# A mixture-of-experts kernel on eight cores: combine weights repeated from rows in SBUF instead of through an array in DRAM

## The chip, the cores and the metric

One Trainium2 chip, all 8 cores, each with its own four rows of the batch; no core talks to another. The metric is the device time of the slowest core in microseconds, the median over runs.

## What is computed

The reference takes x (32 x 250 x 128) and runs one audio layer. A convolution of the signs of x with the signs of a kernel (3 taps, 128 to 64 channels) and a normalisation give h (32 x 248 x 64). One attention block with layer norms is added to h. Then a mixture of eight experts with two chosen per token is added:

```python
gate_scores = jnp.einsum('bsd,ed->bse', x, Wg) + bg
topk_scores, topk_idx = jax.lax.top_k(gate_scores, K)              # K = 2
topk_probs = jax.nn.softmax(topk_scores, axis=-1)
combine = jnp.sum(topk_probs[..., None] * jax.nn.one_hot(topk_idx, E, dtype=x.dtype), axis=-2)
out = jnp.zeros_like(x)
for e in range(E):                                                 # E = 8
    h = jax.nn.relu(jnp.einsum('bsd,hd->bsh', x, W1[e]) + b1[e])   # 64 -> 256
    y = jnp.einsum('bsh,dh->bsd', h, W2[e]) + b2[e]                # 256 -> 64
    out = out + combine[..., e:e + 1] * y
```

`combine` is the array this document is about: eight weights per token, of which two are not zero.

## The kernel before

Each core has four rows of 248 tokens. The first half of the kernel (convolution, attention) works row by row. The mixture works in three steps s = 0, 1, 2 of 1, 2 and 1 rows, so N[s] = 248, 496 and 248 tokens; a row is two tiles of T = 124 tokens, NT[s] = 2, 4 and 2 tiles. Experts are taken in four pairs (PAIRS = 4): expert 2r works on partitions 0 to 63 and expert 2r + 1 on partitions 64 to 127. All experts are computed for all tokens, and the result of each pair is multiplied by its combine weight.

That weight is needed per token along the free dimension and the same on 64 partitions, since the 64 channels of an expert's result lie on partitions. The gate makes it with tokens on partitions. The way from one to the other, for each step:

- `combine(s)` (L907, vector engine) adds the two one-hot parts into `comb`, 124 partitions x (8 experts x NT tiles).
- `comb_T(s)` (L446, TensorE) transposes it in one instruction into PSUM, `cT`: 8 NT partitions (expert, tile) x 124 tokens.
- `comb_T_out(s)` (L603, ScalarE) copies it to SBUF and issues its write to the DRAM array `c_dram[s]`, 8 rows of N[s] tokens (L606).
- `combine_broadcast(s)` (L272, the sync engine SP) waits for that write and issues four transfers (L279): for pairs 0 and 1, then pairs 2 and 3, and of each the even and the odd experts, two rows of `c_dram` repeated over 64 partitions into `cbc` (128 x 4 pairs x N[s]). Two transfers make one half of `cbc`; the semaphore `combine_broadcast{s}_{i}` reaches 32 when half i is there.
- `weigh(i)` (L923, vector engine) waits for its half and computes (y + b2) x cbc from PSUM for step i // 4 and pair i % 4; the last pair of a step goes row by row in `weigh_last(b)` (L931). Sums of the four pairs, a transpose that adds the two partition halves (L495, L503, L512), the residual (L965 to L971) and the stores (L284, L621) follow.

The order on each engine is written out by hand at the end of each engine's function, and `BANKS` (L45) is a hand-made table of who uses which PSUM bank after whom: `wait_filled`, `wait_drained` and `free` wait until the name before in the same bank is done. Bank 1 holds ... `cT0 w1_19 w1_44 last0 cT2 w1_33 out0 last1 last2 out1`, so `cT2` can be transposed only after `weigh_last(0)` has emptied `last0`. On SP the three broadcasts stand behind all loads and ahead of the stores. `w1` is loaded by four transfers into 64 partitions each (L301), `w2` by one into 128 (L302).

Of the kernel before, what the change touches and what calls it, by code (L numbers as in the profile page):

```python
# [5 lines left out]
F32 = mybir.dt.float32  # L6
# [3 lines left out]
ALU = mybir.AluOpType  # L10
# [7 lines left out]
TAPS, C = 3, 64  # L18
SEQ = ROWS - TAPS + 1
E, HID = 8, 256  # L20
# [3 lines left out]
T = SEQ // NJ  # L24
STEP_ROWS = (1, 2, 1)
STEPS = len(STEP_ROWS)
ROWS_OF = [range(sum(STEP_ROWS[:s]), sum(STEP_ROWS[:s + 1])) for s in range(STEPS)]
STEP_OF = [s for s in range(STEPS) for _ in ROWS_OF[s]]
NT = [n * NJ for n in STEP_ROWS]
N = [n * T for n in NT]  # L30
CA = C + 1
PAIRS = E // 2
# [48 lines left out]
def audio_tower(nc, x, by_part, by_chan, by_row_in, table_rev, w1T, w2T, out):  # L81
    ctx = ExitStack()
    with ctx:
        def sb(name, shape, dt=F32):
            return ctx.enter_context(nc.sbuf_tensor(name, shape, dt))

        def sem(name):
            return ctx.enter_context(nc.semaphore(name))
# [3 lines left out]
        id_sb = part[:, P_ID:P_KQ]  # L92
# [71 lines left out]
        gt, oh1, oh2, c1, c2, m8 = (  # L164
            [sb(f"{nm}_{s}", [T, NT[s], E]) for s in range(STEPS)] for nm in ("gt", "oh1", "oh2", "c1", "c2", "m8"))
        i8 = [sb(f"i8_{s}", [T, NT[s], 8], U32) for s in range(STEPS)]
        md, me, ms, p1, p2 = ([sb(f"{nm}_{s}", [T, NT[s]]) for s in range(STEPS)] for nm in ("md", "me", "ms", "p1", "p2"))
        comb = [sb(f"comb{s}", [T, E, NT[s]]) for s in range(STEPS)]
        cT = [sb(f"cT{s}", [E * NT[s], T]) for s in range(STEPS)]
        cbc = [sb(f"cbc{s}", [128, PAIRS, N[s]]) for s in range(STEPS)]  # L170
        c_dram = [nc.dram_tensor(f"c_dram{s}", [E, N[s]], F32, kind="Internal").ap() for s in range(STEPS)]
        prod = [sb(f"prod{i}", [128, N[i // PAIRS]]) for i in range(STEPS * PAIRS)]
        total = [sb(f"total{b}", [128, SEQ]) for b in range(ROWS_OF[-1][0])]
        acc = [sb(f"acc{i}", [128, N[i // 2]]) for i in range(STEPS * 2)]
# [43 lines left out]
        s_oh = sem("gate_one_hot_ready")  # L218
        s_c12 = sem("gate_parts_ready")
        s_cmb = sem("combine_ready")  # L220
        s_cw = [sem(f"combine_written{s}") for s in range(STEPS)]
        s_cb = [[sem(f"combine_broadcast{s}_{i}") for i in range(2)] for s in range(STEPS)]
        s_acc = [sem(f"products_added{i}") for i in range(2 * STEPS)]
        s_total = [sem(f"last_pair_added{b}") for b in range(ROWS_OF[-1][0])]
# [5 lines left out]
        def product(name):  # L230

            return psum[USE[name][0]]

        def wait_filled(eng, name):

            bank, k = USE[name]
            eng.wait_ge(filled[bank], k)

        def wait_drained(eng, name):

            bank, k = USE[name]
            eng.wait_ge(drained[bank], k)

        def fills(ins, name):
            ins.then_inc(filled[USE[name][0]], 1)

        def drains(ins, name):
            ins.then_inc(drained[USE[name][0]], 1)

        def row_columns(b):  # L250

            first = (b - ROWS_OF[STEP_OF[b]][0]) * SEQ
            return slice(first, first + SEQ)
# [13 lines left out]
        @block.sync  # L267
        def _(sp):
            def load_x(b):
                sp.dma_start(x_in[:, b, :], x[:, b, :]).then_inc(s_x[b], 16)  # L270

            def combine_broadcast(s):  # L272

                sp.wait_ge(s_cw[s], 16)
                for i in range(2):
                    pairs = slice(i * PAIRS // 2, (i + 1) * PAIRS // 2)
                    for e2 in range(2):
                        src = c_dram[s].rearrange("(r e) n -> e r n", e=2)[e2, pairs]
                        sp.dma_start(cbc[s][C * e2:C * e2 + C, pairs, :], src.partition_broadcast(C)  # L279
                                     ).then_inc(s_cb[s][i], 16)  # L280

            def store(b):
                wait_drained(sp, f"out{b}")
                sp.dma_start(out_rows[b][0:HANKEL_ROWS], o_sb[b][0:HANKEL_ROWS]).then_inc(s_out, 16)  # L284

            sp.dma_start(chan[:], by_chan).then_inc(s_chan, 16)
            load_x(0)
            load_x(1)
            load_x(2)
            sp.dma_start(rowp[:], by_row_in.partition_broadcast(128)).then_inc(s_row, 16)  # L290
            load_x(3)
            for i, (lo, hi) in enumerate([(0, HANKEL_ROWS), (HANKEL_ROWS, T)]):
                first = table_rev[TABLE - 1 - 2 * MID + NJ * lo:TABLE - 2 * MID + NJ * lo]
                sp.dma_start(hankel[lo:hi, :], bass.AP(tensor=first.tensor, offset=first.offset,
                                                       ap=[[NJ, hi - lo], [1, HANKEL]])).then_inc(s_hank[i], 16)
            for i in range(W1_LOADS):
                pairs = slice(i * PAIRS // W1_LOADS, (i + 1) * PAIRS // W1_LOADS)
                for e2 in range(2):
                    src = w1T.rearrange("c (r e n) -> e c r n", r=PAIRS, e=2)[e2][:, pairs, :]
                    dst = w1_sb[C * e2:C * e2 + C, :, :].rearrange("p (r k) n -> p r (k n)", k=2)[:, pairs, :]  # L300
                    sp.dma_start(dst, src).then_inc(s_w1[i], 16)  # L301
            sp.dma_start(w2_sb[:], w2T).then_inc(s_w2, 16)  # L302
            combine_broadcast(0); combine_broadcast(1); combine_broadcast(2); store(0); store(2); store(1); store(3)
            sp.wait_ge(s_out, 2 * 16 * NB)


        @block.tensor
        def _(pe):
# [7 lines left out]
            def free(name, warm=0):  # L316


                bank, k = USE[name]
                if k > 1:  # L320
                    pe.wait_ge(drained[bank], k - 1)
                keep_busy(psum[bank], warm)
                return psum[bank]
# [122 lines left out]
            def comb_T(s, warm=0):  # L446
                ps = free(f"cT{s}", warm)
                pe.wait_ge(s_cmb, s + 1)
                fills(nc.tensor.transpose(ps[0:E * NT[s], 0:T], comb[s][:].rearrange("p e t -> p (e t)"),
                                          id_sb[0:T, 0:T]), f"cT{s}")  # L450

            def w1(m, warm=0):

# [71 lines left out]
            prob_T(5); scores(3); attend(2, warm=1); prob_T(6, warm=2); x_T(0); prob_T(7, warm=1); gate(0)  # L525
            attend(3); w1(2); w1(0); w1(4); x_T(1); w2(1); x_T(2); w1(6); w1(11); w1(13); gate(1); w1(12); x_T(3)
            comb_T(0); w2(0); w1(9); gate(2); w1(18); w1(22); comb_T(1); w1(10); w1(20); w2_last(0); w2(5); w2(2)
            comb_T(2); w1(14); w1(16); w1(8); w1(15); out_all(0); w2(4); w2_last(1); w2(9); w2(6); w2(8); w2_last(2)
            w2(10); w2_last(3); out_all(2); out_all(1); out_first(3); out_last(3)


        @block.scalar
        def _(act):
# [3 lines left out]
            def drain(name, dst, src):  # L537
                wait_filled(act, name)
                drains(nc.scalar.activation(dst, src, ACT.Copy), name)  # L539
# [61 lines left out]
                nc.scalar.activation(me[s][:], md[s][:], ACT.Exp).then_inc(s_ge, 1)  # L601

            def comb_T_out(s):  # L603
                drain(f"cT{s}", cT[s][:], product(f"cT{s}")[0:E * NT[s], 0:T])
                wait_drained(act, f"cT{s}")
                act.dma_start(c_dram[s].rearrange("e (t n) -> (e t) n", t=NT[s]), cT[s][:]).then_inc(s_cw[s], 16)  # L606

            def relu(n):

# [19 lines left out]
            centre_ffn(1); gate_exp(0); relu(4); centre_ffn(2); relu(0); relu(9); x_T_out(1); centre_ffn(3)  # L629
            x_T_out(2); relu(1); relu(13); relu(22); relu(26); relu(24); comb_T_out(0); gate_exp(1); x_T_out(3)  # L630
            relu(18); relu(37); gate_exp(2); relu(45); comb_T_out(1); relu(21); relu(41); comb_T_out(2); relu(28)
            relu(32); relu(16); relu(31)
            store_last(0); store_last(2); store_last(1); store_last(3)
# [49 lines left out]
        def _(dve):  # L683
# [222 lines left out]

            def combine(s):  # L907
                dve.wait_ge(s_c12, s + 1)
                nc.vector.tensor_tensor(comb[s][:].rearrange("p e t -> p t e"), c1[s][:], c2[s][:], ALU.add
                                        ).then_inc(s_cmb, 1)  # L910

            def relu(n):
# [10 lines left out]
            def weigh(i):  # L923

                s, pair = i // PAIRS, i % PAIRS
                dve.wait_ge(s_cb[s][pair // 2], 32)
                wait_filled(dve, f"y{i}")
                drains(nc.vector.scalar_tensor_tensor(prod[i][:], product(f"y{i}")[:, 0:N[s]], b2_sb[:, pair:pair + 1],  # L928
                                                      cbc[s][:, pair, :], ALU.add, ALU.mult), f"y{i}")

            def weigh_last(b):  # L931

                s, cols = STEP_OF[b], row_columns(b)
                dve.wait_ge(s_cb[s][1], 32)
                wait_filled(dve, f"last{b}")
                drains(nc.vector.scalar_tensor_tensor(prod[PAIRS * s + PAIRS - 1][:, cols], product(f"last{b}")[:, 0:SEQ],  # L936
                                                      b2_sb[:, PAIRS - 1:PAIRS], cbc[s][:, PAIRS - 1, cols],
                                                      ALU.add, ALU.mult), f"last{b}")
# [105 lines left out]
```

## Time and profile before

| | us |
|---|---|
| median of 3 runs | 65.66 (65.5 to 66.26) |
| the profiled execution, device time | 65.13 |
| its span, slowest core (5) | 63.3 |
| spans of the 8 cores | 61.9 to 63.3 |
| PE busy, of the span | 56.1 (89%) |
| DVE (VectorE) busy | 47.2 (75%) |
| ACT (ScalarE) busy | 31.4 (50%) |
| POOL (GpSimd) busy | 12.7 (20%) |

The profile is that of one execution, on its slowest core; the mean granted clock there was 0.990. The span runs from the first to the last instruction, and 1.8 us of the device time lie around it. PE is matmuls, PEld the loading of weights into TensorE, SPq and ACTq the issuing of transfers by SP and ScalarE. The chain that ended last is followed back from the last instruction, at each step to what released it. A busy PE is not PE at its peak, and idle time of an engine that is not the bottleneck costs nothing.

### The profile page before, as it was taken

How to read it: one execution, taken by the hardware profiler on the slowest of the kernel's cores; microseconds unless marked ns; L12 is line 12 of the kernel's file. 1: busy time of each engine (PE TensorE's matmuls, PEld its weight loads, DVE VectorE, ACT ScalarE, POOL GpSimd, SP SyncE). 2: the span in 40 equal slices, each digit the busy share in tenths (PEclk: the TensorE clock that was granted, in tenths of full speed). 3: DMA queues.
4: the chain of work that ended last, by engine and by line, in shares of the span. 5: the costliest groups of instructions: out<-in, count | busy, mean ns of one | idle time of the engine just before them, and what ended most of it. 6: DMA issues, size and time to landing. Idle time of an engine off the chain costs nothing.

```text
span 63.3 us, 1459 instructions; the slowest of 8 cores (61.9 to 63.3 us)
## 1 busy us (share of the span) xinstructions
PE 56.1 (89%) x431; PEld 37.1 (59%) x431; DVE 47.2 (75%) x228; ACT 31.4 (50%) x101; POOL 12.7 (20%) x25
## 2 busy tenths in 40 slices
PE   5999799799999989999999999997999999999000
PEld 3778688657688769966554665532643552658000
DVE  0095799949376998999799899985899767989200
ACT  2601372599999895499975577800485000000000
POOL 2030079650003538351200000000000000270000
PEclk9999999999999999999999999999999999999996
DMA  0788879100000000000000013320099898000310
GB/s 0 219 160 198 206 158 319 57 5 10 0 5 0 0 0 0 10 0 0 0 0 0 10 29 106 127 68 12 16 261 142 220 226 138 6 0 0 83 46 2
DMA packets 4269, 4.49 MB, mean 71 GB/s; under 512 B 633, under 2 KB 4134, under 8 KB 4262
## 3 DMA queue, kind: packets, MB, share of 16 engines
q1 hardware_dynamic: 3910, 4.13, 27.8%
q10 hardware_dynamic: 352, 0.27, 1.4%
q8 instruction: 4, 0.07, 0.4%
q14 instruction: 3, 0.02, 0.1%
HBM read 4.11 MB, written 0.29 MB: 69 GB/s over the span
## 4 chain that ended last, share of the span: by engine, by line
PE 36%; DMA 31%; DVE 12%; SPq 5%; issue 4%; ACT 3%; DVEq 0%
DMA cbc<-c_dram 15%; PE bank L463 10%; DMA c_dram<-cT 8%; DMA x_in<-in_x 8%; PE bank L419 7%; PE bank L477 5%; PE bank L401 4%; SPq L279 4%; PE bank L390 3%; PE bank L408 2%; DVE prod L936 2%; PE bank L314 2%; DVE prod L928 2%; DVE bn L747 2%; PE bank L392 1%
## 5 line engine op out<-in xcount | busy, mean ns | idle before, releaser
L463 PE MATMUL bank<-xT,w_sb 64*128 64x248 f32 (+1 forms) x96 | 15.2, 454 | 0.0
L615 ACT ACTIVATE hid<-bank,part 128x248 f32<-128x248 f32 (+1 forms) x26 | 12.7, 533 | 4.6 <-PE bank L463 4.5
L477 PE MATMUL bank<-hid,w_sb 128*64 128x248 f32 (+1 forms) x104 | 14.5, 425 | 0.1
L919 DVE TENSOR_SCALAR hid<-bank,part 128x248 f32<-128x248 f32 (+1 forms) x22 | 11.7, 561 | 0.8 <-PE bank L463 0.6
L641 POOL TENSOR_TENSOR rstd<-vin,half 124x2 f32<-124x2 f32 x12 | 8.4, 707 | 16.2 <-DVE vin L766 8.6
L477 PEld LDWEIGHTS bank<-hid,w_sb 128*64 128x64 f32 x104 | 7.0, 137 | 6.7 <-issue 2.5
L463 PEld LDWEIGHTS bank<-xT,w_sb 64*128 64x128 f32 x96 | 8.6, 186 | 3.3 <-issue 1.0
L314 PE MATMUL bank<-const-bfloat16-1.0 128*128 128x256 bf16 x46 | 8.6, 322 | 0.8 <-PEq L1037 0.8
L314 PEld LDWEIGHTS bank<-const-bfloat16-1.0 128*128 128x128 bf16 x46 | 5.2, 116 | 2.7 <-issue 1.1
L671 POOL TENSOR_TENSOR total<-acc,prod 128x248 f32<-128x248 f32 x2 | 1.5, 740 | 25.0 <-DVE acc L951 24.6
L928 DVE SCALAR_TENSOR_TENSOR prod<-bank,part,cbc 128x248 f32<-128x248 f32 (+1 forms) x9 | 5.0, 559 | 0.9 <-DMA cbc<-c_dram 0.4
L548 ACT ACTIVATE centred<-h,mv 124x64 f32<-124x64 f32 x16 | 4.8, 349 | 1.6 <-DVE mv L753 1.4
L802 DVE CUSTOM_DVE_ANT_1 s_sb<-bank,hankel 124x248 f32<-124x248 f32 x8 | 3.1, 414 | 2.0 <-PE bank L401 1.8
L419 PE MATMUL bank<-v,pT 124*124 124x128 f32 x32 | 4.5, 283 | 0.0
L585 ACT ACTIVATE prob<-s_sb,smin 124x248 f32<-124x248 f32 x8 | 4.0, 516 | 0.1
L419 PEld LDWEIGHTS bank<-v,pT 124*124 124x124 f32 x32 | 3.8, 186 | 0.5 <-ACT pT L539 0.4
L936 DVE SCALAR_TENSOR_TENSOR prod<-bank,part,cbc 128x248 f32<-128x248 f32 x4 | 1.9, 475 | 1.6 <-DMA cbc<-c_dram 1.5
L539 ACT ACTIVATE pT<-bank 124x248 f32<-124x248 f32 x8 | 2.8, 379 | 0.3 <-PE bank L408 0.2
L747 DVE BATCH_NORM_STATS2 bn<-h 124x6 f32<-124x64 f32 x16 | 2.7, 212 | 0.1
L401 PE MATMUL bank<-kk,zT 64*124 64x248 f32 x16 | 2.7, 418 | 0.1
L753 DVE BATCH_NORM_AGGREGATE mv<-bn 124x2 f32<-124x6 f32 x24 | 2.7, 160 | 0.1
L408 PE MATMUL bank<-part,prob 124*124 124x124 f32 x16 | 2.7, 269 | 0.0
(99 smaller groups left out, 74.9 us busy)
## 6 DMA issues: line engine op xcount, KB each, us to landing
cbc<-c_dram SPq DMA_DIRECT2D x8, 124.0 KB, 4.3
cbc<-c_dram SPq DMA_DIRECT2D x4, 248.0 KB, 5.1
w_sb<-in_w1T SPq DMA_DIRECT2D x4, 128.0 KB, 4.2
w_sb<-in_w2T SPq DMA_DIRECT2D x1, 512.0 KB, 5.1
x_in<-in_x SPq DMA_DIRECT2D x4, 125.0 KB, 4.9
out<-o SPq DMA_DIRECT2D x4, 56.0 KB
part<-in_by_part ACTq DMA_DIRECT2D x1, 206.0 KB, 2.9
rowp<-in_by_row SPq DMA_DIRECT2D x1, 116.5 KB, 5.3
```

The source lines that it names most:

```text
L314: nc.tensor.matmul(ps[:, 0:256], idle[:, 0:128], idle, start=True, stop=True)
L401: fills(nc.tensor.matmul(banks[j][0:T, 0:SEQ], zT[b][half_rows(j), :], kk[b][half_rows(j), :], start=True, stop=True), f"s{NJ * b + j}")
L408: last = nc.tensor.transpose(ps[0:T, k * T:(k + 1) * T], prob[i][:, k * T:(k + 1) * T], id_sb[0:T, 0:T])
L419: last = nc.tensor.matmul(ps[0:T, 2 * j * C:2 * (j + 1) * C], pT[b][:, k, j * T:(j + 1) * T], v[b][:, k, :], start=(k == 0), stop=(k == NJ ...
L463: last = nc.tensor.matmul(product(name)[:, cols], w1_sb[half_rows(e2), slot, :], xT[s][half_rows(e2), :], start=True, stop=True)
L477: last = nc.tensor.matmul(ps[C * e2:C * e2 + C, 0:cols.stop - cols.start], w2_sb[:, 2 * pair + e2, k, :], hid[2 * (SLOTS * s + slot) + e2] ...
L548: last = nc.scalar.activation(centred[i // 2][b][:, j, :], src[:, j, :], ACT.Identity, scale=-1.0, bias=mv[i][b][:, j, 0:1])
L585: nc.scalar.activation(prob[i][:], s_sb[i][:], ACT.Exp, bias=smin[i][:], scale=-1.0, accum_out=rsum[i // NJ][:, i % NJ:i % NJ + 1]).then_i ...
L615: last = nc.scalar.activation(hid[2 * (SLOTS * s + slot) + e2][:], product(name)[:, cols], ACT.Relu, bias=b1_sb[:, unit:unit + 1])
L641: nc.gpsimd.tensor_tensor(rstd[i][b][:], vin[i][b][:], half[:, 0:NJ], ALU.pow).then_inc(s_pow[i], 1)
L919: last = nc.vector.tensor_scalar(hid[2 * (SLOTS * s + slot) + e2][:], product(name)[:, cols], b1_sb[:, unit:unit + 1], 0.0, ALU.add, ALU.max)
L928: drains(nc.vector.scalar_tensor_tensor(prod[i][:], product(f"y{i}")[:, 0:N[s]], b2_sb[:, pair:pair + 1], cbc[s][:, pair, :], ALU.add, ALU ...
```

## The change

`comb` keeps tokens' tiles outside and experts inside. It is transposed tile by tile, each to 8 partitions x 124 columns side by side in the same PSUM bank, so `cT` becomes 8 partitions (experts) x N[s] tokens, and ScalarE copies that. `c_dram`, its write and its semaphore are gone. SP waits for the copy and issues eight transfers per step, one for each expert, whose source is the one row of `cT` repeated 64 times and whose destination is 64 partitions of `cbc`. Each half of `cbc` is now filled by four transfers, so the vector engine waits for 64.

```diff
-        comb = [sb(f"comb{s}", [T, E, NT[s]]) for s in range(STEPS)]
-        cT = [sb(f"cT{s}", [E * NT[s], T]) for s in range(STEPS)]
+        comb = [sb(f"comb{s}", [T, NT[s], E]) for s in range(STEPS)]
+        cT = [sb(f"cT{s}", [E, N[s]]) for s in range(STEPS)]
         cbc = [sb(f"cbc{s}", [128, PAIRS, N[s]]) for s in range(STEPS)]
-        c_dram = [nc.dram_tensor(f"c_dram{s}", [E, N[s]], F32, kind="Internal").ap() for s in range(STEPS)]
...
             def combine_broadcast(s):
 
-                sp.wait_ge(s_cw[s], 16)
-                for i in range(2):
-                    pairs = slice(i * PAIRS // 2, (i + 1) * PAIRS // 2)
-                    for e2 in range(2):
-                        src = c_dram[s].rearrange("(r e) n -> e r n", e=2)[e2, pairs]
-                        sp.dma_start(cbc[s][C * e2:C * e2 + C, pairs, :], src.partition_broadcast(C)
-                                     ).then_inc(s_cb[s][i], 16)
+                wait_drained(sp, f"cT{s}")
+                for e in range(E):
+                    rows = slice(C * (e % 2), C * (e % 2) + C)
+                    sp.dma_start(cbc[s][rows, e // 2, :], cT[s][e:e + 1, :].unsqueeze(1).broadcast_to([1, C, N[s]])).then_inc(s_cb[s][e // PAIRS], 16)
...
             def comb_T(s, warm=0):
                 ps = free(f"cT{s}", warm)
                 pe.wait_ge(s_cmb, s + 1)
-                fills(nc.tensor.transpose(ps[0:E * NT[s], 0:T], comb[s][:].rearrange("p e t -> p (e t)"),
-                                          id_sb[0:T, 0:T]), f"cT{s}")
+                for t in range(NT[s]):
+                    last = nc.tensor.transpose(ps[0:E, t * T:(t + 1) * T], comb[s][:, t, :], id_sb[0:T, 0:T])
+                fills(last, f"cT{s}")
...
             def comb_T_out(s):
-                drain(f"cT{s}", cT[s][:], product(f"cT{s}")[0:E * NT[s], 0:T])
-                wait_drained(act, f"cT{s}")
-                act.dma_start(c_dram[s].rearrange("e (t n) -> (e t) n", t=NT[s]), cT[s][:]).then_inc(s_cw[s], 16)
+                drain(f"cT{s}", cT[s][:], product(f"cT{s}")[0:E, 0:N[s]])
...
             def combine(s):
                 dve.wait_ge(s_c12, s + 1)
-                nc.vector.tensor_tensor(comb[s][:].rearrange("p e t -> p t e"), c1[s][:], c2[s][:], ALU.add
+                nc.vector.tensor_tensor(comb[s][:], c1[s][:], c2[s][:], ALU.add
                                         ).then_inc(s_cmb, 1)
...
             def weigh(i):
 
                 s, pair = i // PAIRS, i % PAIRS
-                dve.wait_ge(s_cb[s][pair // 2], 32)
+                dve.wait_ge(s_cb[s][pair // 2], 64)
...
-                dve.wait_ge(s_cb[s][1], 32)
+                dve.wait_ge(s_cb[s][1], 64)
```

The queue of SP, from the two last loads to the stores, before (-) and after (+); the line numbers of the changed kernel are a few lower throughout, and that alone makes rows differ for the loads and stores:

```order
-L301 DMA w_sb<-in_w1T 64x2x256 x4
-L302 DMA w_sb<-in_w2T 128x1024
-L279 DMA cbc<-c_dram 64x2x248 x4
-L279 DMA cbc<-c_dram 64x2x496 x4
-L279 DMA cbc<-c_dram 64x2x248 x4
-L284 DMA out<-o 112x128 x4
```

```order
+L296 DMA w_sb<-in_w1T 64x2x256 x4
+L297 DMA w_sb<-in_w2T 128x1024
+L275 DMA cbc<-cT 64x1x248 x8
+L275 DMA cbc<-cT 64x1x496 x8
+L275 DMA cbc<-cT 64x1x248 x8
+L279 DMA out<-o 112x128 x4
```

The broadcasts stand at the same place in the queue; each step has eight transfers of one row per partition instead of four of two.

TensorE around the last of the three transposes, in the kernel before (`hid` are the hidden units of an expert, bank1 here holds first `last0`, then `cT2`):

```order
L477 MATMUL bank0<-hid8,w2_sb 64x248 [waits bank7_drained,bank6_drained,w2_loaded,bank0_drained]
L477 MATMUL bank0<-hid9,w2_sb 64x248
L477 MATMUL bank0<-hid10,w2_sb 64x248 [waits bank6_drained,bank7_drained]
L477 MATMUL bank0<-hid11,w2_sb 64x248
L449 MATMUL bank1<-part,comb2 16x124 [waits combine_ready,bank1_drained]
```

And in the changed kernel:

```order
L473 MATMUL bank0<-hid8,w2_sb 64x248 [waits bank7_drained,bank6_drained,w2_loaded,bank0_drained]
L473 MATMUL bank0<-hid9,w2_sb 64x248
L473 MATMUL bank0<-hid10,w2_sb 64x248 [waits bank6_drained,bank7_drained]
L473 MATMUL bank0<-hid11,w2_sb 64x248
L445 MATMUL bank1<-part,comb2 8x124 [waits combine_ready,bank1_drained]
L445 MATMUL bank1<-part,comb2 8x124
```

Nothing moves; one transpose more stands there, and it waits for the same bank. On ScalarE the three issues of L606 are gone and nothing else moves; on the vector engine no instruction moves.

## Rows read from the trace of the kernel before

**Rows 1.** The page, part 4: shares of the chain by engine and line.

```profile
PE 36%; DMA 31%; DVE 12%; SPq 5%; issue 4%; ACT 3%; DVEq 0%
DMA cbc<-c_dram 15%; PE bank L463 10%; DMA c_dram<-cT 8%; DMA x_in<-in_x 8%; PE bank L419 7%; PE bank L477 5%; PE bank L401 4%; SPq L279 4%; PE bank L390 3%; PE bank L408 2%; DVE prod L936 2%; PE bank L314 2%; DVE prod L928 2%; DVE bn L747 
```

**Rows 2.** The chain in order of time: start us, us, what.

```profile
34.29 0.15 ACT cT L539
...
34.47 1.76 DMA c_dram<-cT
...
36.25 0.58 SPq L279
...
38.14 5.38 DMA cbc<-c_dram
...
44.68 3.36 DMA c_dram<-cT
...
48.67 4.31 DMA cbc<-c_dram
```

**Rows 3.** Instructions on tile cbc: their durations, waits, and issue to landing.

```profile
L279 SPq DMA_DIRECT2D cbc<-c_dram x12: 573/592/597, 36.2 to 49.9; - x12
...
  DMA cbc<-c_dram: 1.9, 3
...
DMA to landing us min/median/max: 3.0/4.4/6.2
```

**Rows 4.** Timeline: start, us, engine, line, operation, out<-in.

```profile
29.65 0.38 ACT L596 ACTIVATE xT<-bank 128x248 f32<-128x248 f32 x1
...
33.52 0.43 PE L429 MATMUL bank<-part,xn 124*128 124x124 f32 x2
33.62 0.68 ACT L615 ACTIVATE hid<-bank,part 128x496 f32<-128x496 f32 x1 [0.59 <-PE bank L463]
...
33.78 0.27 PE L449 MATMUL bank<-part,comb 124*16 124x124 f32 x1
...
34.19 0.25 ACT L539 ACTIVATE cT<-bank 16x124 f32<-16x124 f32 x1
...
37.29 0.20 DVE L909 TENSOR_TENSOR comb<-c 124x32 f32<-124x32 f32 x1
```

**Rows 5.** DMA from 8.4 to 9.2 us: the `w1` load alone.

```profile
DMA packets 119, 0.11 MB, mean 142 GB/s; under 512 B 8, under 2 KB 119, under 8 KB 119
...
q1 hardware_dynamic: 119, 0.11, 74.1%
```

**Rows 6.** DMA from 10.3 to 11.0 us: the `w2` load alone.

```profile
DMA packets 55, 0.21 MB, mean 304 GB/s; under 512 B 3, under 2 KB 3, under 8 KB 55
...
q1 hardware_dynamic: 55, 0.21, 79.1%
```

**Rows 7.** DMA from 11 to 12 us: the end of the `w2` load.

```profile
DMA packets 39, 0.11 MB, mean 107 GB/s; under 512 B 13, under 2 KB 13, under 8 KB 39
...
q1 hardware_dynamic: 39, 0.11, 26.7%
```

**Rows 8.** DMA from 39 to 40.2 us: `cbc` of step 0.

```profile
DMA packets 207, 0.19 MB, mean 158 GB/s; under 512 B 16, under 2 KB 207, under 8 KB 207
...
q1 hardware_dynamic: 207, 0.19, 44.2%
```

**Rows 9.** DMA from 36 to 37.6 us: from the first issue of `cbc`.

```profile
DMA packets 2, 0.00 MB, mean 1 GB/s; under 512 B 0, under 2 KB 2, under 8 KB 2
```

**Rows 10.** Timeline of the tail.

```profile
56.39 0.48 DVE L928 SCALAR_TENSOR_TENSOR prod<-bank,part,cbc 128x248 f32<-128x248 f32 x1
...
57.08 0.63 PE L503 MATMUL bank<-part,total 128*124 128x128 f32 x4
...
57.99 0.60 PE L512 MATMUL bank<-part,prod 128*124 128x64 f32 x4
...
58.74 0.28 DVE L965 TENSOR_TENSOR o<-bank,h 124x128 f32<-124x128 f32 x1
```

More of the change, by code:

```diff
@@ L220, in audio_tower @@
         s_cmb = sem("combine_ready")
-        s_cw = [sem(f"combine_written{s}") for s in range(STEPS)]
         s_cb = [[sem(f"combine_broadcast{s}_{i}") for i in range(2)] for s in range(STEPS)]
```

## The prediction, made before the changed kernel ran

> **What bounds the kernel now.** I read the chain by line first [rows 1]: on the slowest core 31% of the 63.3 us belong to DMA, 15% to the copies that fill `cbc` and 8% to the write of `c_dram`; 5% are the sync engine's own issuing. The chain in order of time [rows 2] says where. Step 0: `cT` is drained at 34.44, its write takes 1.76 us, four issues follow at about 0.6 us each, and the last copy lands 5.38 us later, at 43.52, where the vector engine waits with `weigh_last(0)`. Step 2: `cT` at 44.66, its write 3.36 us from 44.68 to 48.04, `cbc` at 52.98. The round trip thus ends the wait twice. What it costs directly is small [rows 3]: the vector engine stands 1.9 us before instructions that read `cbc` because of DMA, in three waits. TensorE and the vector engine are nearly as long. So a shorter trip can give back 1.9 us and hardly more; a longer one has no such limit, since nothing of the end runs without `cbc`.
>
> **The change part by part.**
>
> The write of `c_dram` and its wait go, with three issues on the scalar engine's queue: 1.76 us for step 0 and 3.36 for step 2 on the chain [rows 2].
>
> The transposes become one per tile, 2+4+2 = 8 instead of 3, with a drain over 248 or 496 columns. Two transposes of 124 columns took 0.43 us where one took 0.27, a 248-column drain on ScalarE 0.38 against 0.25, a 496-column one 0.68 [rows 4]. Step 0 and 2 are some 0.3 us later, step 1 about 0.8; TensorE and ScalarE have about 0.5 us more each, hidden wherever they wait for `cbc`. The combine on the vector engine writes the same elements in another order; I put that at nothing, since its size and reading side stay (0.20 us for the largest [rows 4], so at most that either way). It stands behind relus that have work.
>
> SP issues 24 transfers instead of 12, at 573 to 597 ns [rows 3] and 0.04 between. Eight take 5.0 us against 2.4 us plus the write before. Behind them stand only further broadcasts and the stores, which wait for results anyway. The thresholds go from 32 to 64, so a half still needs all its own transfers: experts 0 to 3, then 4 to 7.
>
> The bytes written are the same: 8 experts x 64 copies x (992 + 1,984 + 992) B = 2.03 MB, in rows of the same length. What changes is where they are read. Each transfer now reads one row of `cT`, which lies in one SBUF partition, 64 times, and 16 DMA engines ask that partition at once. No transfer of the kernel before does so, so the price is bounded from the nearest rows. That the SBUF side has its own rate is visible: the `w1` load goes into 64 partitions, moved 142 GB/s, and its packets took 74.1% x 16 x 0.8 us = 9.5 us for 111 rows of 1 KB, 85 ns each [rows 5]. The `w2` load goes into 128 partitions and moved 304 GB/s, 52 packets of 4 KB in 79.1% x 16 x 0.7 = 8.9 us, 24 GB/s for each engine [rows 6]. Twice the partitions, twice the rate. All cores load then, and the row lengths differ, so this is a sign and no proof. The rate of one unhindered stream I take from the end of that load, where few packets overlap [rows 7]: 26.7% x 16 x 1 us = 4.27 us, less 0.1 for 13 small ones, over 26 packets is 160 ns for 4 KB, 25.6 GB/s. A 992-byte packet of `cbc` took 44.2% x 16 x 1.2 = 8.5 us / 191 = 44 ns, 22.3 GB/s [rows 8].
>
> The bounds: at best the source is no limit, 16 streams side by side, and the change gains (below). At worst one partition serves one packet at a time at its full duration: 2.03 MB at 22.3 GB/s is 91 us. I take one stream's rate with long packets, 25.6 GB/s, as the rate at which one row's source can be read, because the overhead of a short packet is the engine's own and 15 others fill it: 2.48 us for an expert of 992 B, 4.96 for one of 1,984 B, so 19.8 + 39.7 + 19.8 = 79.4 us. The 16 engines take the transfers in issue order, but they will not keep in step: at each of the five changes between experts 0 to 3 and 4 to 7 the leaders read the new rows while the laggards finish the old. An expert lasts 2.5 to 5 us, about 15 us over five changes; I take half, 7 us, as an estimate, if the two groups of rows do not hinder each other. That leaves 72.4 us.
>
> The Trainium skill has a price for this (SBUF — State Buffer, Door 1: The DMA port swizzle): DMA reaches partitions 0 to 3 through one port, with 27.6 GB/s measured for a 1 MiB transfer, and partitions 4 to 7 through another. By it the 2.03 MB would take 73.6 us instead of 79.4, and the time below would be some 6 us shorter; [rows 5, 6] agree with its direction, and no row here shows a single port.
>
> **The sum.** `cT` of step 0 drained at 34.44 + 0.3, SP issues at once, and the first packet moves some 1.3 us later: before, the issue at 36.25 had moved 2 packets by 37.6 [rows 2, 9]. So the reading begins at 36.0 and ends at 36.0 + 72.4 = 108.4. It has no gap: step 1's `cT` is ready near 40, long before step 0's reading ends. Step 2's is late by a new chain: the transposes of step 2 wait for bank 1, which `weigh_last(0)` frees after all of step 0's `cbc`, at about 55; but then step 1 is still being read until about 90. From the last `cbc` the end runs as now: `weigh(10)` at 56.39 to the end at 63.3 is 6.9 us [rows 10]. Span 115.3 us. The profiled execution was 65.13 for a span of 63.3, so 1.8 lie around it: **117.1 us**. 65.13 is 0.8% under the median of 65.66, and I leave it there. TensorE will stand idle for long and may finish at a lower clock; that is not in the sum and would be under 1 us, as the tail's matmuls are short (0.63 us at L503, 0.60 at L512) [rows 10].
>
> **The rivals.**
>
> *The source is no limit* (faster). For it: `cbc` was read 64 times per row from one row of `c_dram`, too, and the packets took no longer for that [rows 8]. Against it: DRAM is another memory, and [rows 5, 6]. Then a 62 KB transfer lands about 3 us after its issue (124 KB did in 3.0 at best [rows 3]). Step 0: last issue 34.7 + 7 x 0.63 = 39.1, landed at 42.1, not 43.5. Step 1 is issued from 39.7 to 44.2 and lands by 47.5. Step 2's `cT` comes at 43.6, issues run to 49.1, the first half is there at 49.7 instead of 52.98. All 1.9 us of waiting go, half of the added 0.5 + 0.3 stays: 65.1 - 1.9 + 0.4 = 63.6 us (62.5 to 64.8). It decides at about 110 GB/s: by the chain, the 2.03 MB must be there by the time they are now, 49.9 + 4.3 = 54.2 [rows 2, 3], 18.2 us after 36.0.
> The Trainium skill's rule for estimates (SBUF — State Buffer, Summary: rules for kernel authors) gives 436 GB/s for transfers within SBUF. By it the 2.03 MB would take 4.7 us, the issues alone would set the pace, and this rival would be the forecast. No row here moves bytes within SBUF.
>
> *Two sources at once.* Rows 0 to 3 and rows 4 to 7 are read independently and the engines spread far enough to use both all the time: 79.4 / 2 = 39.7, end 36.0 + 39.7 + 6.9 + 1.8 = 84.4 us. Against it: the queue is issued expert by expert, four of one group in a row, and every engine has a share of each.
>
> *The packet's full duration counts.* 91 us in series, no overlap: 36.0 + 91 + 6.9 + 1.8 = 135.7 us. The same holds if each transfer went through one DMA engine only.
>
> *No difference*: a source at about 110 to 130 GB/s, the shorter trip paying for slower reads. Nothing speaks for just this rate; 65 us.
>
> **How the numbers follow.** Forecast 0.63, two sources at once 0.12, full duration 0.07, source no limit 0.15, no difference 0.03. The forecast's own range is 104 to 129 us: 27 GB/s with 15 us of overlap at one end (75.2 - 15 = 60.2), 22.3 GB/s with 7 at the other (84). Two sources at once is taken in, and full duration just: 80 to 136 us; what lies below holds 0.18. Slower by over 1% (about what a measurement of this kernel can tell from no change) 0.82, within 1% 0.03, faster 0.15.
>
> **What would show it.** Right: the time from issue to landing of `cbc<-cT` grows along each step from some 4 us to tens; the first half of step 0 lands near 46 and the second near 55; DMA stands at 25 to 35 GB/s through the middle of the span in a flat line, with the engines' share high; the vector engine has four or five waits of 8 to 20 us before L922 and L930, and the chain is nearly all DMA `cbc<-cT`. SP's issues stay at 0.6 us, the transposes and drains at the prices above. Wrong: landings after 3 to 4 us and packets of 45 ns, then the gain is 1 to 2 us; or two levels of 50 GB/s, then the groups of partitions are read side by side; or a wait that is not for `cbc` at all.

## The result, and the profile after

The changed kernel takes 107.94 us (median of 4, 107.73 to 108.37) against 65.58 us for the kernel before in the same runs; the ratio is 1.654, 95% interval 1.644 to 1.664. The profiled execution took 107.73 us for a span of 105.9. (For e1 and e8 below, the time is that of the one execution whose cores were held back least in their clock, and the lines shown are of another execution, the profiled one, of 69.07 us in e1 and 71.94 us in e8.)

The page of the changed kernel: its head, the granted clock and the bytes moved in 40 slices of 2.6 us, and the chain by engine and by line.

```profile
span 105.9 us, 1478 instructions; the slowest of 8 cores (104.7 to 105.9 us)
...
PE 65.0 (61%) x436; PEld 40.5 (38%) x436; DVE 47.2 (45%) x228; ACT 31.8 (30%) x101; POOL 12.7 (12%) x25
...
PEclk9999999999999999985557999755965555555998
DMA  0988600000000287888798899488989577776020
GB/s 11 239 172 208 160 6 0 3 0 0 6 0 0 15 28 25 31 47 27 55 32 26 27 27 28 58 34 25 28 25 29 45 28 28 51 27 36 16 75 3
...
SPq 52%; PE 27%; DMA 8%; DVE 4%; issue 3%; ACT 2%; DVEq 0%
SPq L275 52%; DMA cbc<-cT 8%; PE bank L309 6%; PE bank L459 6%; PE bank L414 4%; PE bank L396 2%; PE bank L385 1%; PE bank L403 1%; PE bank L473 1%; PE bank L387 1%; PE bank L362 1%; PE bank L424 1%; PE bank L436 1%; ACT hid L609 1%; PE bank L368 1%
```

The vector engine does the same 47.2 us of work as before. From slice 15 on DMA is 70 to 90% busy in most slices and moves mostly 25 to 30 GB/s, with higher slices between them (up to 58): that is a queue of slow packets, not of many bytes. Against [rows 1] the chain has turned from TensorE and DMA to SP's issuing.

The instructions on `cbc` (durations in ns, min/median/max), their waits, and what waits for them, against [rows 3]:

```profile
L275 SPq DMA_DIRECT2D cbc<-cT x24: 522/2235/4718, 34.9 to 90.7; - x24
...
  DMA cbc<-cT: 41.0, 6
...
DMA to landing us min/median/max: 4.4/9.0/15.3
```

An issue took 0.57 to 0.60 us before; now the median is 2.2 and the longest 4.7. The vector engine waits 41.0 us instead of 1.9.

The chain in order of time, against [rows 2]: step 0's issues, the change to step 1's long rows, step 2's issues, the last landing and what follows.

```profile
34.57 0.28 ACT cT L535
...
34.87 0.52 SPq L275
...
35.43 0.60 SPq L275
...
36.07 0.60 SPq L275
36.67 0.04 issue
36.71 1.54 SPq L275
38.25 0.04 issue
38.29 2.31 SPq L275
...
54.82 4.70 SPq L275
...
68.61 1.48 SPq L275
...
83.83 0.61 SPq L275
...
90.68 8.34 DMA cbc<-cT
99.02 0.03 issue
99.05 0.49 DVE prod L922
```

Three issues pass at 0.5 to 0.6 us, from the fourth on SP stands behind the transfers: in the steady stretches an issue lasts as long as an earlier transfer is read, 2.31 + 0.04 us for rows of 992 B and 4.70 + 0.04 us for 1,984 B. 63,488 B in 2.35 us is 27.0 GB/s, 126,976 B in 4.74 us is 26.8. Where the stream changes between experts 0 to 3 and 4 to 7 single issues are short (1.48, 0.61).

DMA while step 0's first four experts are read (38.3 to 43 us), and at the change to the next four (45 to 45.5 us), against [rows 8]:

```profile
DMA packets 160, 0.13 MB, mean 27 GB/s; under 512 B 32, under 2 KB 160, under 8 KB 160
...
q1 hardware_dynamic: 160, 0.13, 82.8%
```

```profile
DMA packets 75, 0.06 MB, mean 111 GB/s; under 512 B 19, under 2 KB 75, under 8 KB 75
...
q1 hardware_dynamic: 75, 0.06, 100.0%
```

In the first, 82.8% x 16 x 4.7 = 62.3 us for 128 rows is 486 ns a packet; the same packet took 44 ns out of DRAM [rows 8]. In the second, a half microsecond moves 111 GB/s; at the later changes the highest half microsecond moves about 80 to 90 GB/s.

### The profile page after: what moved, and what is told of

Its sections match the earlier page's. It is cut to its first block, busy times and chain, and to the rows that moved or that the text cites. A ratio compares the mean times of both kernels' runs of the same rounds, so it can differ in the third digit from the quotient of the medians.

```text
span 105.9 us, 1478 instructions; the slowest of 8 cores (104.7 to 105.9 us)
## 1 busy us (share of the span) xinstructions
PE 65.0 (61%) x436; PEld 40.5 (38%) x436; DVE 47.2 (45%) x228; ACT 31.8 (30%) x101; POOL 12.7 (12%) x25
## 4 chain that ended last, share of the span: by engine, by line
SPq 52%; PE 27%; DMA 8%; DVE 4%; issue 3%; ACT 2%; DVEq 0%
SPq L275 52%; DMA cbc<-cT 8%; PE bank L309 6%; PE bank L459 6%; PE bank L414 4%; PE bank L396 2%; PE bank L385 1%; PE bank L403 1%; PE bank L473 1%; PE bank L387 1%; PE bank L362 1%; PE bank L424 1%; PE bank L436 1%; ACT hid L609 1%; PE bank L368 1%
## 5 line engine op out<-in xcount | busy, mean ns | idle before, releaser
L473 PE MATMUL bank<-hid,w_sb 128*64 128x248 f32 (+1 forms) x104 | 20.5, 553 | 28.5 <-DVE prod L922 28.5
L473 PEld LDWEIGHTS bank<-hid,w_sb 128*64 128x64 f32 x104 | 9.0, 179 | 38.7 <-DVE prod L922 30.9
L459 PE MATMUL bank<-xT,w_sb 64*128 64x248 f32 (+1 forms) x96 | 16.5, 483 | 0.0
L609 ACT ACTIVATE hid<-bank,part 128x248 f32<-128x248 f32 (+1 forms) x26 | 12.7, 531 | 5.9 <-PE bank L459 5.9
L459 PEld LDWEIGHTS bank<-xT,w_sb 64*128 64x128 f32 x96 | 9.2, 201 | 4.3 <-issue 2.7
L309 PE MATMUL bank<-const-bfloat16-1.0 128*128 128x256 bf16 x46 | 9.5, 350 | 0.8 <-PEq L1031 0.8
L535 ACT ACTIVATE cT<-bank 8x248 f32<-8x248 f32 (+1 forms) x3 | 1.3, 430 | 12.9 <-PE bank L445 12.9
L445 PE MATMUL bank<-part,comb 124*8 124x124 f32 x8 | 1.5, 299 | 5.4 <-DVE prod L930 5.4
L445 PEld LDWEIGHTS bank<-part,comb 124*8 124x8 f32 x8 | 0.5, 86 | 6.6 <-DVE prod L930 6.2
```

Of the source, the lines that this page charges most:

```text
L309: nc.tensor.matmul(ps[:, 0:256], idle[:, 0:128], idle, start=True, stop=True)
L459: last = nc.tensor.matmul(product(name)[:, cols], w1_sb[half_rows(e2), slot, :], xT[s][half_rows(e2), :], start=True, stop=True)
L473: last = nc.tensor.matmul(ps[C * e2:C * e2 + C, 0:cols.stop - cols.start], w2_sb[:, 2 * pair + e2, k, :], hid[2 * (SLOTS * s + slot) + e2] ...
L609: last = nc.scalar.activation(hid[2 * (SLOTS * s + slot) + e2][:], product(name)[:, cols], ACT.Relu, bias=b1_sb[:, unit:unit + 1])
```

## Experiments

**e1: the same transfers, out of DRAM.** Is it the source or the form?

```diff
+                act.dma_start(c_dram[s], cT[s][:]).then_inc(s_cw[s], 16)
...
-                wait_drained(sp, f"cT{s}")
+                sp.wait_ge(s_cw[s], 16)
...
-    cT[s][e:e + 1, :].unsqueeze(1).broadcast_to([1, C, N[s]])
+    c_dram[s][e].partition_broadcast(C)
```

> The changed kernel with one thing put back: cT (8 rows) is written to a DRAM array, and the same 24 one-row transfers read each row from there 64 times. Theory A (a row in SBUF is read at one slow rate, whatever the form of the transfer): the slowness goes, landings 3 to 5 us after issue, 65 to 68 us; a little over before, as each step has eight issues of 0.6 us behind the write. Rival B (the form is slow: one row repeated 64 times, 24 transfers, eight per step): it stays slow, 95 us or more, with SP's issues at 2 us and over.

Measured: 66.25 us, before 65.35. The instructions on `cbc`:

```profile
L277 SPq DMA_DIRECT2D cbc<-c_dram x24: 444/581/703, 36.2 to 54.5; - x24
...
DMA to landing us min/median/max: 2.6/3.6/5.5
```

24 transfers of one row into 64 partitions, at 0.58 us an issue. The form, the number and the destinations are the changed kernel's; only the source is not, and with it comes the write of the array and the wait for that write. Rival B falls, and with it any limit on the written side.

**e2: experts 0 to 3 and 4 to 7 in turn.** One line, all bytes the same.

```diff
-                for e in range(E):
+                for e in (0, 4, 1, 5, 2, 6, 3, 7):
```

> The changed kernel with the eight transfers of a step issued in the order 0, 4, 1, 5, 2, 6, 3, 7, nothing else. Theory A1 (partitions 0 to 3 share one door of about 26 GB/s, partitions 4 to 7 another): the two doors work side by side, 2.03 MB at 45 to 52 GB/s, 39 to 45 us of reading instead of 63, so 84 to 90 us. Rival A2 (SBUF as a source is slow as a whole, or each transfer is): 106 to 110 us as before. Rival A3 (each partition has its own limit): the order does not matter, 106 to 110 us.

Measured: 90.91 us (a second execution: 91.41). DMA over 42 to 76 us:

```profile
DMA packets 1572, 1.75 MB, mean 52 GB/s; under 512 B 318, under 2 KB 1571, under 8 KB 1571
```

52 GB/s, twice 26. Its chain from 76.8 us on:

```profile
76.83 0.49 DVE prod L922
...
77.36 4.97 PE bank L473 x24
```

The first half of the last step is there at 76.8, and the vector engine no longer waits for DMA after that; the reading took some 40 us, as expected. The time is 1 us over the expected range because 5 us of matmuls follow, work that the changed kernel had done while it waited for the second half. A2 and A3 fall: the order matters, and it matters by pairs of groups.

**e3: the eight rows on partitions 0 to 3 and 32 to 35.**

```diff
-        comb = [sb(f"comb{s}", [T, NT[s], E]) for s in range(STEPS)]
-        cT = [sb(f"cT{s}", [E, N[s]]) for s in range(STEPS)]
+        comb = [sb(f"comb{s}", [T, NT[s], 64]) for s in range(STEPS)]
+        cT = [sb(f"cT{s}", [64, N[s]]) for s in range(STEPS)]
...
-    cT[s][e:e + 1, :]
+    cT[s][32 * (e // 4) + e % 4:32 * (e // 4) + e % 4 + 1, :]
```

> The changed kernel with cT spread over 64 partitions, experts 0 to 3 on partitions 0 to 3 and experts 4 to 7 on partitions 32 to 35 (zeros between). By the Trainium skill (SBUF - State Buffer, Door 1: The DMA port swizzle) these eight partitions share one port. Theory A1 with that map: nothing overlaps any more, 2.03 MB at about 26.5 GB/s is 76.6 us, so 36.1 + 76.6 + 6.9 + 1.8 = 121 us (118 to 126). Rival: two groups 32 partitions apart are as separate as 0 to 3 and 4 to 7 are, then 107 to 109 us.

Measured: 121.41 us, expected 121. The chain in order of time, two issues while step 0's rows are read and two while step 1's are, and DMA over 58 to 92 us:

```profile
45.57 2.44 SPq L275
48.01 0.04 issue
48.05 2.43 SPq L275
...
67.36 4.95 SPq L275
72.31 0.04 issue
72.35 4.82 SPq L275
```

```profile
DMA packets 595, 0.91 MB, mean 27 GB/s; under 512 B 126, under 2 KB 595, under 8 KB 595
```

No short issue is left where the group changes. The last transfer is issued at 104.1 us, and the vector engine stands before `weigh(10)` until 111.77:

```profile
111.77 0.48 DVE L925 SCALAR_TENSOR_TENSOR prod<-bank,part,cbc 128x248 f32<-128x248 f32 x1 [0.98 <-DMA cbc<-cT]
```

So the reading took 111.7 - 36.1 = 75.6 us, 1.0 less than expected, and the rest of the span 7.8 us, 0.9 more than expected: that the sum comes out at 121 is in part two small errors that cancel. Over the whole reading 2.03 MB in 75.6 us are 26.9 GB/s; in the steady stretches shown, 63,488 B in 2.48 us and 126,976 B in 4.86 us are 25.6 and 26.1 GB/s: it is a rate of bytes, the same for short rows and long. This is what the Trainium skill's map says (SBUF — State Buffer, Door 1: The DMA port swizzle): partitions 0 to 3 and 32 to 35 are one port. The trace agrees, with 26 to 27 GB/s against the 27.6 that the page measured for four partitions.

**e4: the eight rows four partitions apart** (partition 4e, 32 columns of `comb`, otherwise as e3).

```diff
-    cT[s][e:e + 1, :]
+    cT[s][4 * e:4 * e + 1, :]
```

> The changed kernel with cT spread over 32 partitions, expert e on partition 4e (zeros between), order of issue as it was. Theory A1: each expert has a door of its own, so whenever two transfers are in work they do not hinder each other; with some four transfers in flight this gives 50 to 100 GB/s, 20 to 40 us of reading, so 68 to 85 us. Rival A3 (limit per partition, not per group of four): 106 to 110 us, since the rows had a partition each before. Rival A2 (all of SBUF slow as a source): 106 to 110 us.

Measured: 79.25 us. DMA over 40 to 64 us:

```profile
DMA packets 1396, 1.62 MB, mean 68 GB/s; under 512 B 284, under 2 KB 1395, under 8 KB 1395
```

Only the partitions differ from e3 (and 32 columns are transposed in place of 64), and 42 us lie between the two. 68 GB/s is 2.6 doors at 26 each, out of eight. The likely reason is that only the few transfers in flight can share the doors; no run varies their number.

**e9: two changes of group less.** The 13.5 us between e3 and the changed kernel, tested.

```diff
-                for e in range(E):
+                for e in (range(E) if s != 1 else (4, 5, 6, 7, 0, 1, 2, 3)):
```

> The changed kernel with step 1's eight transfers issued in the order 4, 5, 6, 7, 0, 1, 2, 3, so that the stream changes between the two groups of rows three times instead of five. Theory: the 14 us that the changed kernel's reading (63 us) lies under a single door's rate (76.6 us) are won at the five changes, where the first engines are in the new group while the last are in the old, 2.8 us each: two changes less cost 5 to 6 us, 113 to 114 us. Rival: the two doors overlap throughout, for another reason, and the order within a step does not matter: 107 to 109 us.

Measured: 114.89 us, 7.0 us more, so 3.5 us for each change that was taken away, and 1 us over the expected range. The rival falls. The changes are not alike: the three that are left save 121.4 - 114.9 = 6.5 us against e3, 2.2 us each. What happens in a change is not settled: the engines ahead may be in the new group's transfers already, or each engine may have read ahead and holds packets that it can now write. The bursts of 80 to 111 GB/s above are more than two doors at 27, which speaks for the second; no experiment here separates them.

**e7: experts 4 to 7 issued by GpSimd.**

```diff
-                for e in range(E):
+                for e in range(E // 2):
...
+            def combine_broadcast(s):
+                wait_drained(pool, f"cT{s}")
+                for e in range(E // 2, E):
+                    rows = slice(C * (e % 2), C * (e % 2) + C)
+                    nc.gpsimd.dma_start(cbc[s][rows, e // 2, :], cT[s][e:e + 1, :].unsqueeze(1).broadcast_to([1, C, N[s]])).then_inc(s_cb[s][1], 16)
```

> The changed kernel with experts 4 to 7 of each step issued by GpSimd's queue instead of SP's (the same rows, on partitions 4 to 7; GpSimd is idle then). Theory A1 with the limit in the order of one queue: the 16 engines serve both queues in turn and use both doors, 2.03 MB at 45 to 52 GB/s, 84 to 92 us, like the alternating order. Rival: the first door's waiting packets block an engine for both queues, 100 to 108 us.

Measured: 105.9 us. DMA by queue (q0 is GpSimd's, q1 SP's; packets, MB, share of 16 engines) over 37 to 46 us and over 48 to 64 us:

```profile
DMA packets 367, 0.49 MB, mean 54 GB/s; under 512 B 114, under 2 KB 294, under 8 KB 367
...
q0 software_dynamic: 131, 0.31, 59.5%
q1 hardware_dynamic: 236, 0.18, 44.9%
```

```profile
DMA packets 213, 0.51 MB, mean 32 GB/s; under 512 B 63, under 2 KB 160, under 8 KB 212
...
q0 software_dynamic: 165, 0.41, 89.8%
q1 hardware_dynamic: 47, 0.08, 1.7%
```

At first both doors work, 54 GB/s. Then GpSimd's queue, which SP's does not hold back, has the engines to itself, and one door is used at a time: 32 GB/s, and an issue of SP that lasts 15.8 us. Two queues did not give what the alternating order of one gave. The time is that of the rival, and the rows bear its mechanism out in part: in the second window a packet of GpSimd's queue holds an engine for 89.8% x 16 x 16 us / 165 = 1.39 us, one of SP's for 1.7% x 16 x 16 / 47 = 0.09 us. The door of SP's rows seems free, and the engines that could read through it stand in packets of the other door. What stays open is why SP's queue had only 47 packets beside 165.

**e5 and e6: a mix.** From the kernel before: experts 0 to 3 straight from rows of `cT` four partitions apart, experts 4 to 7 through DRAM; in every step (e5) or in step 0 alone (e6).

```diff
+                if s in DIRECT:
+                    wait_drained(sp, f"cT{s}")
+                    for e in range(E // 2):
+                        sp.dma_start(cbc[s][C * (e % 2):C * (e % 2) + C, e // 2, :],
+                                     cT[s][4 * e:4 * e + 1, :].unsqueeze(1).broadcast_to([1, C, N[s]])).then_inc(s_cb[s][0], 16)
                 sp.wait_ge(s_cw[s], 16)
-                for i in range(2):
+                for i in range(1 if s in DIRECT else 0, 2):
```

> A mix made from the kernel before: in every step experts 0 to 3 (the half of cbc that is needed first) are read from rows of cT four partitions apart, issued at once, and experts 4 to 7 go through DRAM with two transfers as before. Theory A1 (one door per group of four partitions, 26 GB/s each, engines that take transfers in issue order): the direct half moves at some 70 GB/s as in the run with rows four apart, so 0.25 MB take 3.6 us in step 0 and 7.3 us in step 1; step 0 is complete near 42 to 43 instead of 43.5, step 1 near 51, step 2 near 53 to 54. 64.5 to 67.5 us, most likely no better than before. Rival: the doors hold back the DRAM transfers queued behind them by more than the round trip saved, 68 us and over.

> The same mix for step 0 alone; steps 1 and 2 as in the kernel before. Step 0's first half needs no round trip, and its second half shares DRAM with less: complete near 42 to 42.7 instead of 43.5. It gives back up to 1 us of the vector engine's wait before L936, and with it the transposes of step 2: 64.3 to 65.5 us. If step 0's end does not move, or step 1 then sets the pace, it is 65.4 within 0.5 us.

Measured, as means: e5 69.8 us against 65.4 (ratio 1.068, 1.059 to 1.076), e6 65.8 us against 65.4 (1.006, 1.001 to 1.010). In e5 the vector engine's waits on rows of `cT`, and the chain from step 1's last direct issue on:

```profile
  DMA cbc<-cT: 5.1, 2
```

```profile
43.90 9.85 DMA cbc<-cT
...
53.78 0.74 DVE prod L950
...
54.57 4.16 PE bank L488 x16
```

Step 1's four direct rows of 1,984 B are 0.51 MB and landed 9.85 us after the last was issued, with matmuls behind them. The time is in the range of e5's rival, but its mechanism is not what the rows show: the transfers out of DRAM land after 3.3 to 6.5 us, much as before (3.0 to 6.2), and the vector engine never waits for them; the direct rows themselves come late. In e6 nothing is gained: `weigh_last(0)` starts at 43.60 us without a wait for DMA, and at 43.55 in the kernel before, with one of 1.04 us. The vector engine has other work until then. So no version here beats the kernel before.

**e8: no wait for the weights at all.** The broadcasts read an input and start with the loads; the combine weights do not enter the result.

```diff
-                sp.wait_ge(s_cw[s], 16)
...
-                        src = c_dram[s].rearrange("(r e) n -> e r n", e=2)[e2, pairs]
+                        src = w1T[E * e2:E * e2 + PAIRS, 0:N[s]][pairs]
```

> A measurement of what any faster way for the combine weights could give. The kernel before, but the twelve transfers into cbc read rows of the input w1T and are issued right behind the loads, without a wait: the result is not weighted by the combine weights at all. The gate, the transposes and the write of c_dram stay. My price for the rival of a source without limit was 1.9 us of waits: 63.3 to 64.3 us. Rival: TensorE and the vector engine's order set the end anyway, the waits only move, 64.8 to 65.5 us.

Measured: 64.8 us, with 65.51 before: not the gain that was expected, but the lower edge of the rival's range. In that execution seven cores had spans of 61.2 to 62.1 us and the slowest 63.0 at a granted clock of 0.962. In the profiled execution, core 5 kept its clock and had a span of 61.0 us, where the cores of the kernel before have 61.9 to 63.3. The chain of core 5 by engine, and the only wait before instructions on `cbc`:

```profile
PE 66%; DMA 11%; DVE 8%; issue 4%; SPq 3%; POOL 1%; ACT 1%; DVEq 0%; POOLq 0%
```

```profile
  PE bank L478: 2.3, 3
```

The waits for DMA are gone, and the vector engine now waits for TensorE instead, 2.3 us in three waits. The one execution puts the gain at 0.7 us, the quiet cores at 1 to 2; the size stays open between these. It is the best estimate here of what any faster way for these weights can give.

## Why the prediction was right, and where it was off

It said 117.1 us, 80 to 136, slower; the time is 107.9. By its own steps:

- *The source sets the rate.* Right, and now shown: e1 changes the source alone and is fast, e3 and e4 change the partitions alone and differ by 42 us.
- *The rate of one row's source is that of one stream, 25.6 GB/s.* Right in size: 25.6 to 27.0 in e3 and in the changed kernel. The number was one engine's rate, read at the end of the `w2` load [rows 7], and taking it for the rate of a row was only a choice; no run shows why the two are alike, so in the size there is luck. And it is not a partition that serves one stream, it is a door for a group of partitions, the port of the Trainium skill's page (SBUF — State Buffer, Door 1: The DMA port swizzle), which had the map and the number. My upper bound with 22.3 GB/s, a packet's own overhead in series, is refuted by equal rates for both row lengths.
- *The overlap at the five changes, 7 us.* This is the term that was mis-sized. The reading took 99.0 - 36.1 = 62.9 us, not 72.4. In e3, without any overlap, it took 75.6. So the overlap is 12.7 us, near the 15 that I had as its upper end; the other 3.8 us of the miss are the rate, 26.9 GB/s over the whole reading instead of 25.6.
- *Start at 36.0, tail 6.9 us, 1.8 us around the span.* Right: 18 packets had moved by 36.5, and from the last `weigh(10)` at 99.05 to the end at 105.9 are 6.85 us. The clock cost nothing there (next rows).
- *The clock.* In the changed kernel's windows (us; busy and count of PE, PEld, DVE, ACT, POOL; granted clock; DMA share; GB/s) it is the full 2.4 GHz until 46 us, 0.65 in the mean from 60 to 99 us, where TensorE is idle for two thirds and changes between 1.2 and 2.4 GHz, and 0.93 in the tail:

```profile
36.00:46.00 10.00, 7.46 (x56) 3.95 (x52) 5.43 (x27) 4.36 (x10) 0.00 (x0) 1.00 0.81 32
...
60.00:99.00 39.00, 13.52 (x64) 6.10 (x60) 6.26 (x13) 0.16 (x1) 1.46 (x2) 0.65 0.77 34
99.00:105.90 6.90, 1.66 (x12) 1.36 (x12) 2.46 (x8) 0.00 (x0) 0.00 (x0) 0.93 0.12 30
```

- *The second chain through bank 1.* It came as said: the transposes of step 2 waited for `weigh_last(0)` at 53.49 (forecast 55), and step 1 was still being read. The first half of step 0 was there by 45.78 (forecast 46).
- *Transposes and drains.* Two transposes 0.38 us, four 0.59, the drains 0.37 and 0.56; the forecast was 0.43 and 0.68 for two transposes and the wide drain.
- *What would show it.* Missed in one point that shows in several signs: SP's issues did not stay at 0.6 us. With three transfers not yet read the next issue waits, up to 4.7 us, so 52% of the chain is booked on SP and only 8% on DMA `cbc<-cT`, and the landings grow to 15.3 us and not to tens. The vector engine's waits were six, of 2.2 to 13.3 us, not four or five of 8 to 20, and at the changes DMA's rate was no flat line. None of this changed the sum for the reading's rate, since the transfers queue either way.
- *The rivals.* "Two sources at once" is right as a mechanism, and the order of issue decides it: e2 has it at 91 us, where I had priced 84; the reading took the 40 us of that price, the tail was longer. "The source is no limit" priced 1.9 us of waits as a gain; e8 takes all of them away and gives 0.7 to 2 us, since TensorE comes next.

The rows that spoke for a slow source were [rows 5, 6]: a load into 64 partitions at half the rate of one into 128. They were a sign, from loads that differ in more than that.

## What to carry to other kernels

A DMA that repeats one SBUF row over many partitions reads through one narrow door, here 26 to 27 GB/s for all 16 engines together, however few bytes the row has: count copies x bytes and not the row. A round trip through DRAM, whose writes took 1.8 to 4.8 us, was the cheap way for 2 MB of copies. If rows must be read from SBUF, put them four partitions apart (79 us here, against 121 with all behind one door and the same bytes), or at least issue rows of different groups in turn (91 us); the two together were not tried. And look first at how long the consumer waits now: that was 1.9 us, and taking all of it away gave 0.7 to 2.

## What the runs showed that was not expected

- An issue on SP took 0.6 us for the first three transfers and then as long as a transfer is read, up to 4.7 us, with slow transfers in the queue (15.8 us beside GpSimd's queue). Out of DRAM in e1 none of the 24 took over 0.7 us.
- At the changes of group DMA moved more than two doors' rate for some 0.5 us: 111 GB/s at the first change, about 80 to 90 at the others.
- GpSimd's queue took 89.8% of the engines' time where SP's had 1.7%, both with transfers outstanding; by packets it was 165 to 47.
- ScalarE's issue of four rows of `cT` four partitions apart took 1.07 us in e6 and 0.56 to 1.31 in e5, where the whole `cT` took 0.31 to 0.36 in the kernel before.
